# Attention scores from two half-precision pieces on 32-row tiles, with channel mixing moved into the attention loop

## The edit

q and k are split into two fp16 pieces (high, and what is left, each scaled) in place of three bf16 ones. A head's stack is 32 rows, four products of pieces, and four heads of a group lie on the four 32-row tiles of TensorE. The stacks are filled by DMAs from SBUF to SBUF; the first group's keys and the first 512 queries go at once, the rest once the flag is read. One bias for all heads and queries, given to the exponential, takes the place of the query shifts. TensorE issues the four scores of a unit behind one wait, for the later of the two PSUM slots. The channel mixing is cut into matmuls of 256 columns, put behind units of the first query block in the accumulator bank that the attention doesn't use just then; its ReLU moves to VectorE, its gate's exponentials stand behind units 26, 31, 38 and 43 on ScalarE, and its last product is read from PSUM by VectorE. The exact path is rewritten as a branch of its own, left out of the diff below.

```diff
+    UNIT = 2.0 ** 23
+    SPLIT = (2.0 ** 12 * SCALE / math.log(2.0), 2.0 ** 11)
...
+        piece = wkv_in[:, 0:2 * T].bitcast(fp16).rearrange("p (s k t) -> p s k t", s=2, k=2)
+        sq = wkv_in[:, 2 * T:2 * T + 2 * CH].bitcast(bf16).rearrange("p (r s t) -> p r s t", r=2, s=2)
...
-            def load_stack(s, c, done):
-                for half in range(2):
-                    rows = slice(64 * half + 2, 64 * half + HR)
-                    sp.dma_start((q_stack, k_stack)[s][rows, :, c], stacked_rows[s][half][:, :, c]).then_inc(done, 16)
...
+            def stack(s, g, c, done):
+
+                for b in range(NB):
+                    k = b // 2 if s == 0 else b % 2
+                    sp.dma_start(stacks[s][b::NB, g, c], piece[HG * HD * g:HG * HD * (g + 1), s, k, c]).then_inc(done, 16)
+
+            for j in range(NC):
                 sp.wait_ge(S["piece_ready"], 2 * j + 1)
-                for b, m in ((0, 3), (3, 2), (5, 1)):
-                    sp.dma_start(stacked[1, :, b:b + m, CH * j:CH * (j + 1)], piece[1][j][:, 0:m, :]).then_inc(k_mid[j], 16)
-
-            store_k(0)
-            sp.wait_ge(S["piece_ready"], 2)
-            store_q(0, q_mid[0])
-            for j in range(NC):
-
-                if j + 1 < NC:
-                    store_k(j + 1)
-                sp.wait_ge(k_mid[j], 48)
-                load_stack(1, slice(CH * j, CH * (j + 1)), stack_in)
+                stack(1, 0, slice(CH * j, CH * (j + 1)), k_first_in[j])
                 if j == 0:
-                    sp.wait_ge(q_mid[0], 48)
-                    load_stack(0, slice(0, CH), q_in)
-            sp.wait_ge(S["flag_ready"], 1)
-            wide = sp.value_load(flag[0:1, 0:1], min_val=0, max_val=1)
-            with sp.If(wide):
-
-                sp.wait_ge(S["piece_ready"], 2 * NC)
-                for j in range(1, NC):
-                    store_q(j, q_all_mid)
-                sp.wait_ge(q_all_mid, 48 * (NC - 1))
-                for j in range(1, NC):
-                    load_stack(0, slice(CH * j, CH * (j + 1)), q_all_in)
-                sp.wait_ge(q_all_in, 32 * (NC - 1))
-
-                sp.wait_ge(S["wide_step"], 4)
-
-            for part, c in enumerate((slice(0, CH), slice(CH, T))):
-                sp.wait_ge(S["shift_ready"], part + 1)
-                sp.dma_start(shifts[:, :, c], shiftp[:, :, c]).then_inc(shift_mid[part], 16)
-                sp.wait_ge(shift_mid[part], 16)
-                for half in range(2):
-                    sp.dma_start(q_stack[64 * half:64 * half + 2, :, c],
-                                 shifts.rearrange("(g a) k t -> a k g t", a=2)[half, :, :, c]).then_inc(shift_in[part], 16)
+                    sp.wait_ge(S["piece_ready"], 2)
+                    stack(0, 0, slice(0, CH), q_first_in)
...
+            def attention():
+                for g in range(1, G):
+                    stack(1, g, slice(0, T), k_in[g])
+                    stack(0, g, slice(0, T), q_in[g])
+                    if g == 1:
+                        stack(0, 0, slice(CH, T), q_rest_in)
+                for s in range(2):
...
+                    act.activation(piece[:, s, 0, c], bank[2 + s], ACT.Copy, scale=SPLIT[s]).then_inc(S["high_ready"], 1)
...
+            def exps(r, u):
+                for half in range(2):
+                    n = 2 * u + half
+                    act.wait_ge(S["scores_mm"], r * (2 * G * NKT) + n + 1)
+                    if u >= 4 and half == 0:
+                        act.wait_ge(S["pv_mm"], r * (G * NKT) + u - 3)
+                    b = 2 * (n % 3)
+                    act.activation(probs[:, u % 4, 2 * half:2 * half + 2, :], psum[:, b:b + 2, :], ACT.Exp,
+                                   bias=bias[:, 0:1], scale=1.0 / (UNIT / math.log(2.0))).then_inc(S["exps_done"], 1)
+
+            def attention():
+                act.wait_ge(S["bias_ready"], 1)
                 for u in range(G * NKT):
-                    for half in range(2):
-                        n = 2 * u + half
-                        act.wait_ge(S["scores_mm"], r * (2 * G * NKT) + n + 1)
-                        if u >= 4 and half == 0:
-                            act.wait_ge(S["pv_mm"], r * (G * NKT) + u - 3)
-                        b = 2 * (n % 3)
-                        act.activation(probs[:, u % 4, 2 * half:2 * half + 2, :], psum[:, b:b + 2, :], ACT.Exp, scale=SCALE).then_inc(S["exps_done"], 1)
-
-            with act.Fori(0, NQ) as r:
-                exps(r)
+                    exps(0, u)
+                    if u == 26:
+                        exp_r(0)
+                    if u == 31:
+                        exp_r(1)
+                    if u == 38:
+                        exp_r(2)
+                    if u == 43:
+                        exp_r(3)
+                with act.Fori(1, NQ) as r:
+                    for u in range(G * NKT):
+                        exps(r, u)
...
-                    dve.tensor_tensor(left[:, s, :], bank[2 + s], p[:, 0, :], ALU.subtract).then_inc(S["left_ready"], 1)
-                    dve.wait_ge(S["left_ready"], 2 * j + 2 - s)
-                    dve.tensor_copy(p[:, 1, :], left[:, s, :]).then_inc(S["middle_ready"], 1)
...
+                    dve.scalar_tensor_tensor(piece[:, s, 1, c], bank[2 + s], SPLIT[s], piece[:, s, 0, c],
+                                             ALU.mult, ALU.subtract).then_inc(S["piece_ready"], 1)
...
+            dve.tensor_scalar(bias[:, :], bank[7][:, P:P + 1], -0.5 * SCALE, None, ALU.mult).then_inc(S["bias_ready"], 1)
...
-            def split_shift(c):
-                step(dve.tensor_scalar(norm[:, c], norm[:, c], nbest[:, 1:2], -0.5, ALU.add, ALU.mult))
-                settle()
-                step(dve.tensor_copy(shiftp[:, 0, c], norm[:, c]))
-                settle()
-                step(dve.tensor_tensor(shiftp[:, 1, c], norm[:, c], shiftp[:, 0, c], ALU.subtract))
-                settle()
-                dve.sem_inc(S["shift_ready"], 1)
...
+            def attention():
+                dve.sem_inc(S["acc_free"], 2)
+                dve.sem_inc(S["div_step"], 1)
+                relu(0)
+                relu(1)
+                relu(2)
+                divide(0, 0)
+                relu(3)
+                gate(0)
+                divide(0, 1)
+                gate(1)
+                gate(2)
+                gate(3)
+                mixing_v(0)
+                divide(0, 2)
+                mixing_v(1)
+                mixing_v(2)
...
-            def scores(r, u, wrap):
+            def scores(r, u):
 
                 g, kt = divmod(u, NKT)
-                for half in range(2):
-                    n = 2 * u + half
-                    if n >= 3:
-                        pe.wait_ge(S["exps_done"], r * (2 * G * NKT) + n - 2)
-                    elif wrap and n < 2:
-                        pe.wait_ge(S["exps_done"], r * (2 * G * NKT) + n - 1)
-                    for h in range(2):
-                        pair = HG // 2 * g + half
-                        rows = slice(64 * h, 64 * h + HR)
-                        mm = pe.matmul(bank[2 * (n % 3) + h], k_stack[rows, pair, P * kt:P * (kt + 1)],
-                                       q_stack[rows, pair, r * CH:(r + 1) * CH], start=True, stop=True)
-                    mm.then_inc(S["scores_mm"], 1)
...
+                n = r * (2 * G * NKT) + 2 * u
+                if n == 2:
+                    pe.wait_ge(S["v_aug_ready"], NC)
+                if n:
+                    pe.wait_ge(S["exps_done"], n if r and u == 0 else n - 1)
+                for h in range(HG):
+                    rows = slice(HR * h, HR * (h + 1))
+                    mm = pe.matmul(bank[2 * ((2 * u + h // 2) % 3) + h % 2], k_stack[rows, g, P * kt:P * (kt + 1)],
+                                   q_stack[rows, g, r * CH:(r + 1) * CH], start=True, stop=True)
+                    if h % 2:
+                        mm.then_inc(S["scores_mm"], 1)
...
+            def mix_part(b, w, j, k, done):
+
+                half, part = divmod(k, 2)
+                c = slice(CH * j + CH // 2 * half, CH * j + CH // 2 * (half + 1))
+                out = bank[b][:, CH // 2 * half:CH // 2 * (half + 1)]
+                if part == 0:
+                    pe.matmul(out, mix[:, w, 0, :], xnT[:, c.start + 1:c.stop + 1], start=True, stop=False)
+                else:
+                    mm = pe.matmul(out, mix[:, w, 1, :], xnT[:, c], start=False, stop=True)
+                    if half:
+                        mm.then_inc(done, 1)
...
+            def channel_mix(u):
+
+                g, k = divmod(u, NKT)
+                b = 7 - g % 2
+                if k == 2:
+                    pe.wait_ge(S["acc_free"], g + 2)
+                if g == 0 and 2 <= k < 14:
+                    key_part(b, (k - 2) // 4, (k - 2) % 4)
+                if g == 1 and 2 <= k < 6:
+                    key_part(b, 3, k - 2)
+                if g == 1 and 6 <= k < 10:
+                    gate_part(b, 0, k - 6)
```

(356 more changed lines are left out.)

359 lines of the change are left out of this document (112 added, 247 removed).

## What the kernel has to compute

```python
xn = _layernorm(x)
q, k, v = split(xn @ w_qkv)              # 16 heads of 8 channels, T = 2048
att = softmax(q k^T / sqrt(8))           # 16 x 2048 x 2048
attention = (att v) @ w_out
xr = mu_r * xn + (1 - mu_r) * shifted(xn)    # channel mixing, shifted by one token
xk = mu_k * xn + (1 - mu_k) * shifted(xn)
mixing = sigmoid(xr W_r) * (square(relu(xk W_k)) W_v)
x = x + attention + mixing
```

## Baseline

| | before |
|---|---|
| time, median of 3 | 671.68 us (671.59 to 671.9) |
| profiled execution | 671.76 us, span 670.0 us |
| ScalarE busy | 551.1 us |
| TensorE matmul busy | 551.7 us |
| VectorE busy | 226.3 us |
| first and last exponential of attention start | 182.4 and 657.4 us |
| granted TensorE clock, mean | 0.972 |

### One profiled run, no edit

The page is one execution under the profiler, slowest core; times in us unless marked ns, Lnnn a source line. Parts: engine busy times, 40 slices in busy tenths (PEclk is TensorE's granted clock), DMA queues, the critical chain, the costliest instruction groups (busy, mean ns, idle before and its releaser), DMA issues.

```text
span 670.0 us, 10845 instructions
## 1 busy us (share of the span) xinstructions
PE 551.7 (82%) x3826; PEld 163.2 (24%) x3827; DVE 226.3 (34%) x348; ACT 551.1 (82%) x716; POOL 73.4 (11%) x88
## 2 busy tenths in 40 slices
PE   2974999389488888888888888888888888888885
PEld 2634998244111111111111111111111111122122
DVE  5599970487831130303113030311303031130304
ACT  1263666056399999999999999999999999988983
POOL 6173443244000000000000000000000000000000
PEclk9996999789889999999999999999999999999998
DMA  9323654239770000002000000300000000001000
GB/s 213 114 97 68 160 151 114 63 110 215 159 194 1 5 2 4 5 1 51 1 5 2 4 5 1 51 1 5 2 4 5 0 5 1 5 2 35 2 20 16
DMA packets 34802, 31.78 MB, mean 47 GB/s; under 512 B 6425, under 2 KB 29051, under 8 KB 34762
## 3 DMA queue, kind: packets, MB, share of 16 engines
q1 hardware_dynamic: 33514, 29.07, 18.3%
q0 software_dynamic: 1248, 2.14, 0.9%
HBM read 18.93 MB, written 11.61 MB: 46 GB/s over the span
## 4 chain that ended last, share of the span: by engine, by line
ACT 36%; issue 32%; PE 16%; DMA 6%; DVE 4%; POOL 2%; ACTq 2%; SPq 1%; POOLq 0%; DVEq 0%
ACT probs L557 36%; PE psum L915 3%; PE psum L906 3%; PE psum L1058 2%; POOL routed L404 2%; DMA moe<-buf_b 1%; DMA stacked<-probs 1%; ACTq L553 1%; PE psum L916 1%; PE psum L1074 1%; DMA buf_b<-moe 1%; PE psum L865 1%; DMA shifts<-xn 1%; PE psum L900 1%; DMA wts<-in_w_t 1%
## 5 line engine op out<-in xcount | busy, mean ns | idle before, releaser
L557 ACT ACTIVATE probs<-psum 128x1024 f32<-128x1024 f32 x512 | 470.1, 1183 | 14.7 <-PE psum L1074 14.7
L1058 PE MATMUL psum<-probs,v_aug 128*9 128x512 f32 x2048 | 269.0, 597 | 62.3 <-ACT probs L557 62.3
L1074 PE MATMUL psum<-q_stack,k_stack 50*128 50x512 bf16 x1024 | 157.1, 384 | 9.9 <-DMA q_stack<-shifts 8.6
L799 DVE COPY y_work<-psum 128x512 f32<-128x512 f32 x15 | 10.4, 692 | 342.4 <-PE psum L1058 342.4
L1074 PEld LDWEIGHTS psum<-q_stack,k_stack 50*128 50x128 bf16 x1024 | 29.8, 94 | 230.0 <-ACT probs L557 211.8
L1058 PEld LDWEIGHTS psum<-probs,v_aug 128*9 128x9 f32 x2048 | 30.4, 88 | 188.1 <-ACT probs L557 185.3
L807 DVE RECIPROCAL y_work<-y_work 128x512 f32<-128x512 f32 x15 | 50.3, 3353 | 0.5
L460 ACT ACTIVATE v_aug<-psum,b 128x128 f32<-128x128 f32 x92 | 26.3, 368 | 16.5 <-PE psum L906 13.8
L410 POOL DMA_INDIRECT moe<-buf_b x23 | 25.3, 1099 | 40.6 <-ACT buf_b L469 39.5
L859 PE MATMUL psum<-ident,xn 128*128 128x128 f32 x32 | 7.2, 373 | 23.9 <-DVE xn L586 23.9
L915 PE MATMUL psum<-q_stack,v_aug 128*128 x184 | 24.5, 276 | 1.3 <-ACT buf_b L469 1.2
(11 more groups left out here) (172 smaller groups left out, 365.2 us busy)
## 6 DMA issues: line engine op xcount, KB each, us to landing
q_stack<-in_expert_w SPq DMA_DIRECT2D x23, 256.0 KB, 2.8
k_stack<-stacked SPq DMA_DIRECT2D x8, 384.0 KB
q_stack<-stacked SPq DMA_DIRECT2D x8, 384.0 KB, 6.4
q_stack<-in_expert_w SPq DMA_DIRECT2D x1, 2048.0 KB
stacked<-probs SPq DMA_DIRECT2D x5, 384.0 KB, 3.3
routed<-pad SPq DMA_DIRECT2D x1, 1518.0 KB, 12.3
buf_b<-routed SPq DMA_DIRECT2D x23, 64.0 KB, 2.1
stacked<-probs SPq DMA_DIRECT2D x5, 256.0 KB, 3.4
```

Source lines behind the costliest of these rows:

```text
L557: act.activation(probs[:, u % 4, 2 * half:2 * half + 2, :], psum[:, b:b + 2, :], ACT.Exp, scale=SCALE).then_inc(S["exps_done"], 1)
L1058: mm = pe.matmul(bank[6 + g % 2][32 * h:32 * h + HD + 1, :], v_aug[:, kt, HG * g + h, :], probs[:, u % 4, h, :], start=(kt == 0), stop=(kt ...
L1074: mm = pe.matmul(bank[2 * (n % 3) + h], k_stack[rows, pair, P * kt:P * (kt + 1)], q_stack[rows, pair, r * CH:(r + 1) * CH], start=True, st ...
```

## Forecast, written ahead of the run

The prediction took ScalarE's 512 exponentials, 470.1 us, to set the pace from 189 us to the tail. 671.7 - 21 (earlier start) + 2.2 (gate exponentials) + 3 (stalls) gave about 656 us, range 650 to 664 us.

## Measured

Slower: a run takes 5.2% more time than it did.

The changed kernel takes 706.34 us (704.83 to 707.53, 4 runs) against 671.63 us of the kernel before on the same chip; the ratio is 1.0516, 95% interval 1.0495 to 1.0538. The forecast was 656 us.

A forecast was written before the change was run, and what follows sets the result against it.

The forecast's parts named there:

- Nothing in the change shortens an exponential, so the gain must come from when the first one starts: ScalarE's 512 attention exponentials: stay at 0.918 us each, 470.1 us busy; gain only from the first one's start at 182.44 us.
- The way to the slower side: Attention scores: in series or behind the later slot, 256 units wait 0.1 us each; about 675 us, slower given 0.03.
- The early start: Before attention: without shifts, HBM store and mixing, the first exponential starts at about 161 us instead of 182.44, 21 us earlier.
- The mixing: First query block: four gate exponentials cost about 2.2 us, 40 half-width matmuls about 0.5 us each, with 3 us of stalls.
- is just the 1.84 us that ScalarE leaves: Mixing units on TensorE: values 1.05, scores 0.3 and mixing 0.5 us fit the time of a unit's two exponentials.

## Review

### Why the prediction was wrong

**Main cause: the bias column lengthens every exponential by 0.087 us, on the engine that sets the pace.** The change replaces the query shifts, which cost two rows of the matmul and a trip through HBM once, by a bias column that ScalarE reads in each of its 512 exponentials. With that column alone taken from the changed kernel, it took 666.99 us instead of 706.34; with a column of zeros alone given to the kernel before, it took 716.28 us instead of 671.2. In a steady query block the pace of one exponential went from 0.918 to 1.005 us, 44.6 us over 512, and back to 0.918 us once the column was gone. Taking it away gave back 39 us and not 45, since the first query block then waits longer for TensorE: it took 11.3 us more than its exponentials, against 7.3 us with the column.

**The step that failed** is "Nothing in the change shortens an exponential, so the gain must come from when the first one starts". The first half is true, but the prediction never asked whether something lengthens one. It had named ScalarE as the engine that sets the pace, then priced the start, the mixing and the scores, and put the edit on that engine's own instruction at nothing without a reason. The diff shows it: `bias=bias[:, 0:1]` is new on it. What the runs showed in its place is 0.087 us more for each of 512 exponentials. A hint at the price was in the page of the kernel before too. In the experts' stage two groups of ScalarE of 128x128 differ by a column, though also in their function (GELU against a copy):

```profile
L460 ACT ACTIVATE v_aug<-psum,b 128x128 f32<-128x128 f32 x92 | 26.3, 368 | 16.5 <-PE psum L906 13.8
L454 ACT ACTIVATE v_aug<-psum 128x128 f32<-128x128 f32 x23 | 6.4, 278 | 7.7 <-PE psum L900 7.4
```

368 less 278 is 90 ns, and 512 times that gives an estimate of 46 us. The Trainium skill has the price as well: "ScalarE: Activation LUTs", section "What ACT_TABLE_LOAD costs", gives about 93 ns for each [128,1] pointer operand of an ACTIVATE. The traces come near it: 87 to 89 ns here.

**The way to the slower side was the wrong one.** The prediction's was that the four scores run in series, or behind the later of two slots, and make every unit wait; it gave 675 us for that, though its own terms, 0.1 us in 256 units and 0.3 us more in 40, add 38 us to 656. Neither set the time. The four scores on 32-row tiles take 0.40 us a unit against 0.61 us before; and with a wait for each slot put back alone, the changed kernel took 706.89 us, no change.

**The early start was right, a little oversized.** 21 us were forecast; the first exponential starts at 163.72 us instead of 182.44, 18.7 us earlier. The trips of the stacked pieces (8.79 us) and of the shifts (6.01 us) are gone from the chain. The last norms come at 152.86 us, near the 154 forecast; from there the flag, the value copies, 3.72 us between the last of these matmuls and the first score, and a table load of 1.28 us take 10.9 us instead of 7. What the 3.72 us are stays open: the profile shows no wait in them.

**The mixing was undersized.** It was given 2.2 us for the gate's exponentials and 3 us for stalls. Without the bias column the first query block runs from 163.31 to 292.15 us, 128.8 us, where 128 exponentials at 0.918 us are 117.5: 11.3 us more. The gate's exponentials are 1.9 us of this (four times 0.47 us, 217.65 to 218.12 us), near the 2.2 forecast; a stuttering start and the edge to the next block are a part. The stalls in the mixing units are, by estimate, 7 us instead of 3: 40 units at 2.015 us instead of 1.84. The step that failed here is "is just the 1.84 us that ScalarE leaves". Its sizes were low: the scores are 0.40 us and not 0.3, a mixing matmul takes 0.63 us on the chain and not 0.5, so values, mixing and scores are 2.06 us in a row. And it set TensorE's turn alone against ScalarE's, where in these units one round goes through both engines: 2.06 us and then 1.97 us of exponentials, 4.03 us for two units whose four exponentials need 3.67. This is read from the chain; no run left the mixing out.

**The rest of the miss** is at the edges of the query blocks. There the first scores wait for all exponentials of the block before, and ScalarE sits idle: 0.57 (part of the 11.3 us above), 1.15 and 1.34 us without the bias column, where the kernel before has no gap from 298.89 to 600 us. That this wait is the cause is read from the code and the trace; it wasn't tried by itself. Start, first block and later edges together explain about 9 of the 11 us by which the kernel without the column stays above 656 us.

The sum that holds, from spans 670.0 to 704.1 us: 18.7 us saved at the start; 44.6 us added by the bias column; about 6 us by the first block beyond that (163.72 to 299.70 us is 136.0, its 128 exponentials are 128.7, and the kernel before lost about 1 us there too, in the gaps of its ScalarE timeline below); 2.1 us at the two later edges. That gives 34 us, and 34.1 were measured.

```profile
186.91 1.94 ACT L557 ACTIVATE probs<-psum 128x1024 f32<-128x1024 f32 x2 [0.70 <-PE psum L1074]
189.08 121.16 ACT L557 ACTIVATE probs<-psum 128x1024 f32<-128x1024 f32 x132 [0.23 <-PE psum L1074]
```

### What to carry to other kernels

Once an engine is busy all the time, price first what the diff does to that engine's own instruction, each operand included, and multiply by its count; only then count what is saved elsewhere. A shift that is the same for all elements need not ride on the instruction that sets the pace: here leaving it out of the exponential was worth 39 us, and a softmax divides it out where the range allows. Work moved into the slack of a second engine fits only if the whole round through both engines (here 2.06 us of values, mixing and scores, then 1.97 us of exponentials, for two units) is shorter than what the first engine needs for the same units (3.67 us); the second engine's busy share alone doesn't tell.

### What the runs showed of the hardware that was not expected

- A bias column on an ACTIVATE of 128x1024 adds 87 to 89 ns to its pace (1.005 against 0.918 us back to back in the changed kernel; 45.6 us over 512 when zeros are added in the kernel before).
- Four fp16 scores of 128x512 on 32-row tiles take 0.40 us of TensorE in one go; four bf16 ones in two pairs on 64-row tiles took 0.61 us. Where ScalarE sets the pace, those 0.21 us a unit gave nothing: without the bias column the pace in the steady blocks was 0.918 us as before, and TensorE only waited longer ahead of the values, 97.6 us in all against 62.3.
